# A recommendation tower on one core: the chain of a quarter spread over four steps, and the row scaling moved to GpSimd

## The chip, the cores and the metric

The kernel runs on one core of a Trainium2 chip. The metric is device time in microseconds of one execution. Five engines work side by side, each through its own list of instructions in order, and they meet only in semaphores: PE (TensorE), DVE (VectorE), ACT (ScalarE), POOL (GpSimd) and SP (SyncE, which issues plain DMAs).

## The reference

For each of 2048 samples 26 embedding rows of 64 numbers are fetched by index; they pass a projection with a layer norm, a mix over the 26 features with a second layer norm, the products of all pairs of the results, a linear layer with a third layer norm, and three dense layers:

```
e = stack([tbl_f[ids[:, f]] for f in range(26)])      # 2048 x 26 x 64
x = layer_norm(dense @ Wd.T)                          # 128 numbers a sample
y = layer_norm(einsum('bnd,ed->bne', e, Ws))
y = layer_norm(einsum('bne,pn->bep', y, Wsi))         # 32 vectors a sample
T = concat([x, y]);  Z = einsum('bnd,bmd->bnm', T, T)
z = layer_norm(Z[lower triangle] @ Wl.T)[:384]
h = relu(concat([z, dense]) @ W1 + b1); h = relu(h @ W2 + b2)
out = h @ W3                                          # 2048 x 1
```

## The kernel before

The samples are worked in 16 tiles of 128. The rows of a tile are 13 chunks: a chunk is 128 table rows for the lower 64 samples in its left half, and as many for the upper 64 in its right half. POOL brings each half by one gather (line 549, an indirect DMA of 128 rows); before the two gathers of a chunk it adds the table's first row to the two columns of row numbers (line 545) and waits for that add on the semaphore ids_ready. There are two buffers for the rows, so POOL may be up to two tiles ahead; its only other wait is that the rows of the tile two back have been scaled (rows_scaled, line 537).

The 13 chunks of a tile are four quarters of 4, 3, 3 and 3 chunks; there are 64 quarters. For quarter k the work is a chain over three engines, by functions: turn (PE, transposes the rows) -> keep_turned (ACT, copies them out of PSUM) -> gram_product (PE) -> square_form and row_mean_square (DVE) -> row_root (ACT) -> row_reciprocal (DVE, signals rstd_done) -> scale_rows (DVE) -> mix (PE, weights `wsi_b`) -> keep_high (ACT) -> keep_low (DVE) -> project (PE) -> keep_y (DVE) -> square (ACT) -> y_mean_square (DVE) -> y_root (ACT) -> y_reciprocal and y_scale (DVE, writes `r_vec`) -> interact (PE, 32 pairs of small products) -> keep_z (ACT, into `zs`). When a tile has its four quarters, SP moves zs through HBM into `zd`, and once a tile follow linear (PE), linear_root (ACT), linear_reciprocal (DVE), scale_z (ACT), turn_z (PE), keep_turned_z (ACT), first_layer (PE), relu_1 (ACT), second_layer (PE), relu_2 (ACT), third_layer (PE) and keep_out (ACT).

The order is written out by hand. Each engine walks the steps w = 0, 1, 2, ...; step w holds, on every engine, what the kernel lets run there. Before, step w holds the whole chain of quarter w from turn up to keep_y, and of quarter w - 1 what is behind that; the per-tile work of tile t lies in the steps 4t + 4 to 4t + 11. What comes ahead of the steps (x, folded weights) is called the preparation.

Of the kernel before, what the change touches and what calls it, by code (L numbers as in the profile page):

```python
# [19 lines left out]
I32 = mybir.dt.int32  # L20
# [38 lines left out]
STAGES = QUARTERS + 2 * BANKS  # L59
# [27 lines left out]
def block_rows(k):  # L87
    return PLACES[k][0], PROJ - PLACES[k][1]

# [8 lines left out]
def tower(nc, io):  # L98
    with ExitStack() as ctx:
# [50 lines left out]
        ids = [sb(f"ids{i}", [P, 2 * CHUNKS], I32) for i in range(2)]  # L150
# [35 lines left out]
        ids_seen = sem("ids_seen")  # L186
# [57 lines left out]

        def over_tiles(eng, body):

            body(0, 0, True, True, False, False)  # L250
            body(1, 1, True, True, True, False)
            body(2, 0, True, True, True, True)
            body(3, 1, True, True, True, True)
            with eng.Fori(2, TILES // 2 - 1) as i:
                body(i * 2, 0, True, True, True, True)
                body(i * 2 + 1, 1, True, True, True, True)
            body(TILES - 2, 0, True, True, True, True)
            body(TILES - 1, 1, False, True, True, True)
            body(TILES, 0, False, False, True, True)
            body(TILES + 1, 1, False, False, False, True)  # L260


        @block.vector
        def _(dve):
# [111 lines left out]
            def square_form(k):  # L376
                t, q = divmod(k, BANKS)
                dve.wait_ge(gram_done, k + 1)
                if t:
                    dve.wait_ge(mix_done, min(k - 2, BANKS * t))  # L380
                a, b = GROUPS[q][0], GROUPS[q][-1] + 1
                v.tensor_tensor(scaled[:, a:b, :], bank_g[:, 0:(b - a) * P].rearrange("p (c n) -> p c n", n=P),  # L382
                                rows[t % 2][:, a:b, :], ALU.mult).then_inc(quad_done, 1)

            def row_mean_square(k):
# [5 lines left out]
                v.tensor_reduce(row_var[:, 2 * a:2 * b], scaled[:, a:b, :].rearrange("p c (a d) -> p (c a) d", d=D),  # L391
                                AX_X, ALU.add).then_inc(var_done, 1)

            def row_reciprocal(k):
                t, q = divmod(k, BANKS)
                dve.wait_ge(row_std_done, k + 1)
                if t:
                    dve.wait_ge(rows_scaled, k - 3)
# [3 lines left out]
            def scale_rows(k):  # L402
                t, q = divmod(k, BANKS)
                dve.wait_ge(rstd_done, k + 1)
                dve.wait_ge(var_done, k + 1)
                a, b = GROUPS[q][0], GROUPS[q][-1] + 1
                v.tensor_tensor(scaled[:, a:b, :].rearrange("p c (a d) -> p (c a) d", d=D),  # L407
                                rows[t % 2][:, a:b, :].rearrange("p c (a d) -> p (c a) d", d=D),
                                row_r[:, 2 * a:2 * b].rearrange("p (n o) -> p n o", o=1)
                                .broadcast_to([P, 2 * (b - a), D]), ALU.mult).then_inc(rows_scaled, 1)  # L410
# [53 lines left out]
            for w in range(STAGES):  # L464
                tile, q = divmod(w, BANKS)
                new, old = w < QUARTERS, 1 <= w <= QUARTERS
                if old:
                    y_mean_square(w - 1)
                if new:
                    square_form(w)  # L470
                    row_mean_square(w)
                if old:
                    y_reciprocal(w - 1)
                    y_scale(w - 1, 0)
                if new:
                    row_reciprocal(w)
                    scale_rows(w)
                if old:
                    y_scale(w - 1, 1)
# [6 lines left out]
                if q == 3 and 1 <= tile <= TILES:  # L486
                    linear_reciprocal(tile - 1)
                if new:
                    keep_low(w, 0)
                    keep_low(w, 1)  # L490
                    keep_y(w, 0)
                    keep_y(w, 1)

# [35 lines left out]
        def _(pool):  # L529
            pool.wait_ge(s_ids, 32)  # L530

            def gather(t, par, more, load, inter, top):
                if not load:
                    return
                if top:

                    pool.wait_ge(rows_scaled, len(GROUPS) * (t - 1))

                if top:
                    for g in range(len(GROUPS)):  # L540
                        pool.wait_ge(gathered[par][g], (t - par) * (16 * len(GROUPS[g])))
                for n in range(2 * CHUNKS):
                    c, blk = divmod(n, 2)
                    if blk == 0:
                        nc.gpsimd.tensor_tensor(ids[par][:, n:n + 2], ids_all[:, bass.ds(t * (2 * CHUNKS) + n, 2)],  # L545
                                                row_base[:, n:n + 2], ALU.add).then_inc(ids_ready, 1)
                        pool.wait_ge(ids_ready, t * CHUNKS + c + 1)  # L547
                        pool.sem_inc(ids_seen, 1)  # L548
                    nc.gpsimd.indirect_dma_start(  # L549
                        rows[par][:, c, D * blk:D * (blk + 1)], None, io["table"],  # L550
                        bass.IndirectOffsetOnAxis(ap=ids[par][:, n:n + 1], axis=0)).then_inc(gathered[par][group_of(c)], 16)

            over_tiles(pool, gather)
# [466 lines left out]
```

## Time and profile before

| what | value |
|---|---|
| median of 3 runs | 755.63 us (755.06 to 759.62) |
| the profiled execution's own time | 757.17 us |
| its span in the profile | 755.4 us |
| busy: PE, weight loads | 564.8 us, 432.3 us |
| busy: DVE, ACT, POOL | 501.6 us, 333.6 us, 461.5 us |
| mean granted TensorE clock | 0.939 |

The span runs from the first to the last record of the trace; 1.8 us of the execution's own time lie around it. Busy time counts an instruction from its start to its end on its engine, also where several engines are busy at once, so the columns don't add up to the span. An engine can be what everything waits for without being busy all the time, when its gaps are its own.

### The profile page before, as it was taken

Reading aid. Unit: us, or ns where it says so; the run is one execution under the profiler, and the core shown is the slowest. Engines: PE = TensorE matmul, PEld = TensorE weight load, DVE = VectorE, ACT = ScalarE, POOL = GpSimd, SP = SyncE. Lnnn points to the kernel's source line nnn. Section 1 sums busy time; section 2 is a strip of 40 time slices with the busy share of each in tenths; the row PEclk is TensorE's granted clock in tenths of the full one; section 3 lists DMA queues with packets and bytes.
Section 4 is the critical chain, followed back from the end, with each engine's and each line's share of the span. In section 5 each row is a group of like instructions: output and inputs, shape, how many; then the busy total and the mean of one; then the engine's idle time right before and its main releaser. Section 6 shows DMA issues by size and latency. Waiting matters only on the chain.

```text
span 755.4 us, 18142 instructions
## 1 busy us (share of the span) xinstructions
PE 564.8 (75%) x6783; PEld 432.3 (57%) x6783; DVE 501.6 (66%) x837; ACT 333.6 (44%) x791; POOL 461.5 (61%) x628
## 2 busy tenths in 40 slices
PE   3575867777878787878787786877678687777866
PEld 3443645656566665757575665756465565555544
DVE  3757677777777777777767775676767576767720
ACT  0325434454545445444444443445534444444422
POOL 5666666666666666666666666666666666666200
PEclk9778679999999999999989998899999999999989
DMA  8300020202020211102021201102020110202010
GB/s 300 119 22 20 20 70 20 69 21 68 20 69 20 68 23 50 37 21 70 22 67 22 70 20 45 45 21 68 21 68 20 53 38 22 69 22 67 13 49 0
DMA packets 27202, 36.43 MB, mean 48 GB/s; under 512 B 8917, under 2 KB 17775, under 8 KB 26607
## 3 DMA queue, kind: packets, MB, share of 16 engines
q1 hardware_dynamic: 13808, 21.65, 8.2%
q0 software_dynamic: 13312, 13.66, 8.0%
q8 instruction: 54, 0.88, 0.5%
q14 instruction: 28, 0.23, 0.1%
HBM read 26.09 MB, written 9.18 MB: 47 GB/s over the span
## 4 chain that ended last, share of the span: by engine, by line
POOL 49%; issue 42%; PE 3%; DMA 1%; POOLq 1%; DVE 1%; ACT 1%; SPq 0%; DVEq 0%; ACTq 0%
POOL rows L549 41%; POOL ids L545 7%; PE bank_z L670 1%; DMA zx<-zs 1%; PE bank_d L690 1%; POOLq L547 1%; PE bank_z L701 1%; POOLq L548 0%; PE bank_a L634 0%; DMA rows<-in_table,ids 0%; DMA row_base<-in_row_base 0%; SPq L520 0%; PE bank_z L623 0%; PE bank_z L708 0%; DMA zd<-zx 0%
## 5 line engine op out<-in xcount | busy, mean ns | idle before, releaser
L549 POOL DMA_INDIRECT rows<-in_table,ids x416 | 408.3, 982 | 237.5 <-POOL ids L545 165.9
L417 DVE TENSOR_TENSOR mixed<-bank_a,mixed 64x512 fp32r<-64x512 f32 x128 | 88.1, 689 | 93.9 <-ACT mixed L818 89.2
L818 ACT CAST mixed<-bank_a 64x512 fp32r<-64x512 f32 x128 | 74.3, 581 | 136.1 <-PE bank_a L634 134.5
L634 PE MATMUL bank_a<-wsi_b,scaled 128*128 128x192 f32 (+3 forms) x512 | 91.4, 324 | 47.4 <-DVE scaled L407 47.3
L634 PEld LDWEIGHTS bank_a<-wsi_b,scaled 128*128 128x128 f32 x512 | 79.6, 198 | 79.0 <-DVE scaled L407 78.5
L623 PE MATMUL bank_z<-gram,rows_t 128*128 128x128 f32 x416 | 71.6, 318 | 48.8 <-ACT rows_t L801 48.7
L435 DVE TENSOR_REDUCE y_var<-y_sq 128x32 f32<-128x1024 f32 x64 | 78.1, 1220 | 44.5 <-ACT y_sq L787 44.5
L787 ACT ACTIVATE y_sq<-y 128x512 f32<-128x512 f32 x128 | 80.6, 630 | 60.0 <-DVE y L425 53.3
L623 PEld LDWEIGHTS bank_z<-gram,rows_t 128*128 128x128 f32 x416 | 59.6, 218 | 62.3 <-ACT rows_t L801 62.3
L450 DVE TENSOR_TENSOR r_vec<-y,y_r 128x512 f32<-128x512 f32 x128 | 88.2, 690 | 2.2
L670 PE MATMUL bank_z<-wl,zd 128*128 128x512 f32 x160 | 79.5, 628 | 3.6 <-DMA zd<-zx 3.6
L382 DVE TENSOR_TENSOR scaled<-bank_z,rows 128x512 f32<-128x512 f32 (+1 forms) x64 | 37.8, 591 | 43.9 <-PE bank_z L623 40.4
L643 PE MATMUL bank_b<-mixed,proj_hi 128*128 128x512 f32 x64 | 32.8, 512 | 38.5 <-DVE mixed L417 38.5
L690 PE MATMUL bank_d<-z_t,w 128*128 128x128 f32 x384 | 59.3, 296 | 2.2 <-ACT z_t L862 2.2
L809 ACT ACTIVATE row_std<-row_var,eps 128x8 f32<-128x8 f32 (+1 forms) x64 | 19.2, 300 | 91.4 <-DVE row_var L391 91.4
L657 PE MATMUL bank_z<-r_vec 128*32 128x35 f32 x4096 | 57.9, 203 | 1.0 <-DVE r_vec L450 0.5
L545 POOL TENSOR_TENSOR ids<-ids_all,row_base 128x2 int32<-128x2 int32 x208 | 53.0, 255 | 7.3 <-DMA row_base<-in_row_base 3.1
L690 PEld LDWEIGHTS bank_d<-z_t,w 128*128 128x128 f32 x384 | 54.2, 213 | 2.7 <-issue 2.7
L670 PEld LDWEIGHTS bank_z<-wl,zd 128*128 128x128 f32 x160 | 45.3, 302 | 17.8 <-DMA zd<-zx 3.8
L617 PE MATMUL bank_z<-ident,rows 128*128 128x128 f32 x208 | 35.8, 287 | 25.5 <-DMA rows<-in_table,ids 23.1
L657 PEld LDWEIGHTS bank_z<-r_vec 128*32 128x32 f32 x4096 | 47.9, 111 | 11.7 <-issue 4.8
L617 PEld LDWEIGHTS bank_z<-ident,rows 128*128 128x128 f32 x208 | 25.8, 145 | 41.0 <-DMA rows<-in_table,ids 32.4
(106 smaller groups left out, 755.4 us busy)
## 6 DMA issues: line engine op xcount, KB each, us to landing
zx<-zs SPq DMA_DIRECT2D x16, 560.0 KB, 3.1
rows<-in_table,ids POOLq DMA_INDIRECT x416, 2.4
dense_t<-in_dense_t SPq DMA_DIRECT2D x1, 2048.0 KB, 8.5
wl<-in_wl SPq DMA_DIRECT2D x1, 1280.0 KB, 13.1
w<-in_w SPq DMA_DIRECT2D x1, 1280.0 KB, 16.2
zd<-zx SPq DMA_DIRECT2D x16, 80.0 KB
wsi_b<-in_wsi_b SPq DMA_DIRECT2D x1, 1248.0 KB, 11.2
zd<-zx SPq DMA_DIRECT2D x16, 70.0 KB
```

What stands on the lines that cost most here:

```text
L417: v.tensor_tensor(mixed[other, k % 2, blk, :], bank_m[own, :], mixed[own, k % 2, blk, :].bitcast(F32), ALU.subtract).then_inc(mix_lo, 1)
L435: v.tensor_reduce(y_var[:, k % BANKS, :], y_sq[:, k % 2, :, :].rearrange("e a (s p) -> e (a s) p", p=PROJ), AX_X, ALU.add).then_inc(y_var_ ...
L450: ins = v.tensor_tensor(r_vec[:, quad:quad + SPB // QUAD, :, Y0:PAD], y[:, k % 2, blk, :].rearrange("e (g s p) -> e g s p", g=SPB // QUAD, ...
L545: nc.gpsimd.tensor_tensor(ids[par][:, n:n + 2], ids_all[:, bass.ds(t * (2 * CHUNKS) + n, 2)], row_base[:, n:n + 2], ALU.add).then_inc(ids_ ...
L549: nc.gpsimd.indirect_dma_start(rows[par][:, c, D * blk:D * (blk + 1)], None, io["table"], bass.IndirectOffsetOnAxis(ap=ids[par][:, n:n + 1 ...
L623: mm = pe.matmul(bank_g[:, n * P:(n + 1) * P], rows_t[:, c, :], gram[:], start=True, stop=True)
L634: mm = pe.matmul(bank_m[:, o:o + num * PROJ], scaled[:, c, :], wsi_b[:, w0:w0 + num, :], start=(n == 0), stop=(n == len(wins) - 1), skip_g ...
L657: mm = pe.matmul(bank_i[PROJ * s:PROJ * (s + 1), n * ITEMS:(n + 1) * ITEMS], own[:, Y0:PAD], own, start=True, stop=True)
L670: mm = pe.matmul(bank_l, zd[:, :, s], wl[:, s, :], start=(s == 0), stop=(s == STEPS - 1))
L690: mm = pe.matmul(bank_d[:, k * TILE:(k + 1) * TILE], w1[:, c, k * P:(k + 1) * P], z_t[:, c, :] if c < 3 else dense[c - 3], start=(c == 0), ...
L787: nc.scalar.activation(y_sq[:, k % 2, blk, :], y[:, k % 2, blk, :], ACT.Square).then_inc(y_squared, 1)
L818: nc.scalar.copy(mixed[own, k % 2, blk, :], bank_m[own, :]).then_inc(mix_hi, 1)
```

## The change

The same arithmetic, in another order and partly on another engine:

- POOL scales the rows itself, a chunk at a time (scale_chunk, in place of DVE's scale_rows). In front of the two gathers of chunk i it scales chunk i - 7 (SCALE_LAG = 7) and adds the row numbers of chunk i + 1, not of chunk i. It writes the sums in place, into `ids_all`, and is written out without a loop. Ahead of a quarter's first scaling it waits for rstd_done, and for mix_done of the tile before.
- The squares of square_form have a buffer of their own (`quad`).
- The chain of a quarter is divided over the steps: up to row_reciprocal in step w, mix to project in step w + 2 (LAG_M), keep_y to y_root in w + 3 (LAG_Y), y_reciprocal to keep_z in w + 4 (LAG_R). The per-tile work begins in step 4t + 10 (linear) and ends in step 4t + 17 (keep_out). There are 80 steps instead of 72.
- first_layer is split: the 8 products of the dense features (first_dense) run in step 4t + 11, the 12 of z_t in step 4t + 13. The products themselves, interact among them, are as they were.

```diff
-STAGES = QUARTERS + 2 * BANKS
+STAGES = QUARTERS + 4 * BANKS
+LAG_M, LAG_Y, LAG_R = 2, 3, 4
+LINEAR, DENSE = 10, 11
+ALL_CHUNKS = TILES * CHUNKS
+SCALE_LAG = (CHUNKS + 1) // 2
...
+def tile_of(w, first):
+    return (w - first) // BANKS
+def due(w, first):
+    return (w - first) % BANKS == 0 and 0 <= tile_of(w, first) < TILES
...
@@ gpsimd @@
-                for n in range(2 * CHUNKS):
-                    c, blk = divmod(n, 2)
-                    if blk == 0:
-                        nc.gpsimd.tensor_tensor(ids[par][:, n:n + 2], ids_all[:, bass.ds(t * (2 * CHUNKS) + n, 2)],
-                                                row_base[:, n:n + 2], ALU.add).then_inc(ids_ready, 1)
-                        pool.wait_ge(ids_ready, t * CHUNKS + c + 1)
-                        pool.sem_inc(ids_seen, 1)
-                    nc.gpsimd.indirect_dma_start(
-                        rows[par][:, c, D * blk:D * (blk + 1)], None, io["table"],
...
+            def add_base(m):
+                n = m % (2 * CHUNKS)
+                nc.gpsimd.tensor_tensor(ids_all[:, m:m + 2], ids_all[:, m:m + 2], row_base[:, n:n + 2], ALU.add)\
+                    .then_inc(ids_ready, 1)
+            def scale_chunk(i):
+                t, c = divmod(i, CHUNKS)
+                q = group_of(c)
+                if c == GROUPS[q][0]:
+                    pool.wait_ge(rstd_done, BANKS * t + q + 1)
+                    if t:
+                        pool.wait_ge(mix_done, min(BANKS * (t - 1) + q + 2, BANKS * t))
+                nc.gpsimd.tensor_tensor(scaled[:, c, :].rearrange("p (a d) -> p a d", d=D),
+                                        rows[t % 2][:, c, :].rearrange("p (a d) -> p a d", d=D),
+                                        row_r[:, 2 * c:2 * c + 2].rearrange("p (n o) -> p n o", o=1)
+                                        .broadcast_to([P, 2, D]), ALU.mult).then_inc(rows_scaled, 1)
+            add_base(0)
+            for i in range(ALL_CHUNKS + SCALE_LAG):
+                if i >= SCALE_LAG:
+                    scale_chunk(i - SCALE_LAG)
+                if i < ALL_CHUNKS:
...
+                    if i + 1 < ALL_CHUNKS:
+                        add_base(2 * i + 2)
...
+                    pool.wait_ge(ids_ready, i + 1)
+                    for blk in range(2):
...
@@ tensor @@
+                if w < QUARTERS:
                     turn(w)
+                if LAG_M <= w < QUARTERS + LAG_M:
+                    mix(w - LAG_M)
+                if w < QUARTERS:
                     gram_product(w)
+                if LAG_R <= w < QUARTERS + LAG_R:
+                    interact(w - LAG_R)
...
+                if due(w, LINEAR + 2):
+                    turn_z(tile_of(w, LINEAR + 2))
+                if due(w, LINEAR + 3):
+                    first_layer(tile_of(w, LINEAR + 3))
+                if due(w, LINEAR + 5):
+                    second_layer(tile_of(w, LINEAR + 5))
+                if due(w, LINEAR + 6):
+                    third_layer(tile_of(w, LINEAR + 6))
+                if due(w, LINEAR):
+                    linear(tile_of(w, LINEAR), range(0, 3))
+                if due(w, LINEAR + 1):
+                    linear(tile_of(w, LINEAR + 1), range(3, STEPS))
+                if LAG_M <= w < QUARTERS + LAG_M:
+                    project(w - LAG_M)
+                if due(w, DENSE):
+                    first_dense(tile_of(w, DENSE))
```

Three places show the order. First POOL, anywhere in the middle of a tile, with the semaphores on which an instruction waits. Before:

```order
L545 TENSOR_TENSOR ids<-ids_all,row_base 128x2
L549 DMA rows<-in_table,ids 128x64 [waits ids_ready]
L549 DMA rows<-in_table,ids 128x64
L545 TENSOR_TENSOR ids<-ids_all,row_base 128x2
L549 DMA rows<-in_table,ids 128x64 [waits ids_ready]
L549 DMA rows<-in_table,ids 128x64
```

And now, from the second quarter of the first tile on:

```order
L523 TENSOR_TENSOR scaled<-rows,row_r 128x128
L513 TENSOR_TENSOR ids_all<-ids_all,row_base 128x2
L544 DMA rows<-in_table,ids_all 128x64 [waits ids_ready]
L544 DMA rows<-in_table,ids_all 128x64
L523 TENSOR_TENSOR scaled<-rows,row_r 128x128 [waits rstd_done]
L513 TENSOR_TENSOR ids_all<-ids_all,row_base 128x2
L544 DMA rows<-in_table,ids_all 128x64 [waits ids_ready]
```

A scaling stands in front of each pair of gathers, and the sum for which the first gather of a pair waits is one pair old.

Then DVE, one quarter of three chunks. Before:

```order
L435 TENSOR_REDUCE y_var<-y_sq 128x32
L382 TENSOR_TENSOR scaled<-bank_z,rows 128x384
L391 TENSOR_REDUCE row_var<-scaled 128x6
L442 RECIPROCAL y_r<-y_std 128x32
L450 TENSOR_TENSOR r_vec<-y,y_r 128x16x32
L400 RECIPROCAL row_r<-row_std 128x6
L407 TENSOR_TENSOR scaled<-rows,row_r 128x384
L450 TENSOR_TENSOR r_vec<-y,y_r 128x16x32
L417 TENSOR_TENSOR mixed<-bank_a,mixed 64x512 x2
L425 TENSOR_TENSOR y<-bank_b,y_bias 128x512
L425 TENSOR_TENSOR y<-bank_c,y_bias 128x512
```

And now:

```order
L425 RECIPROCAL y_r<-y_std 128x32
L433 TENSOR_TENSOR r_vec<-y,y_r 128x16x32 x2
L408 TENSOR_TENSOR y<-bank_b,y_bias 128x512
L408 TENSOR_TENSOR y<-bank_c,y_bias 128x512
L375 TENSOR_TENSOR quad<-bank_z,rows 128x384
L384 TENSOR_REDUCE row_var<-quad 128x6
L400 TENSOR_TENSOR mixed<-bank_a,mixed 64x512 x2
L418 TENSOR_REDUCE y_var<-y_sq 128x32
L393 RECIPROCAL row_r<-row_std 128x6
```

The scaling is gone from the list, and the reciprocal of the rows, for which POOL waits, is now the last instruction of the step, behind two differences (L400) and the long sum (L418).

Last PE, at the end of the program. Before, from the last projection to the last interaction (L657):

```order
L643 MATMUL bank_c<-mixed,proj_hi 128x512
L644 MATMUL bank_c<-mixed,proj_lo 128x512
L677 MATMUL bank_z<-ident,z_row 128x128 x3
L690 MATMUL bank_d<-z_t,w 128x128 x3
L690 MATMUL bank_d<-dense_t,w 128x128 x2
L690 MATMUL bank_d<-z_t,w 128x128 x3
L690 MATMUL bank_d<-dense_t,w 128x128 x2
L657 MATMUL bank_z<-r_vec 32x35 x32
```

And now, from the steps 65 to 67:

```order
L688 MATMUL bank_d<-z_t,w 128x128 x12
L636 MATMUL bank_b<-mixed,proj_hi 128x512
L637 MATMUL bank_b<-mixed,proj_lo 128x512
L636 MATMUL bank_c<-mixed,proj_hi 128x512
L637 MATMUL bank_c<-mixed,proj_lo 128x512
L650 MATMUL bank_z<-r_vec 32x35 x32
L663 MATMUL bank_z<-wl,zd 128x512 x3
L650 MATMUL bank_z<-r_vec 32x35 x32
L698 MATMUL bank_z<-h,w 128x128 x8
```

The last projection stands two steps behind the last turn, and the last interaction (the lower L650) four steps behind it, with per-tile work of older tiles in between.

## Rows read from the trace of the kernel before

**Rows 1.** The page: busy time, share of the span, instructions of each engine.

```profile
PE 564.8 (75%) x6783; PEld 432.3 (57%) x6783; DVE 501.6 (66%) x837; ACT 333.6 (44%) x791; POOL 461.5 (61%) x628
```

**Rows 2.** The page: the chain that ended last, by engine.

```profile
POOL 49%; issue 42%; PE 3%; DMA 1%; POOLq 1%; DVE 1%; ACT 1%; SPq 0%; DVEq 0%; ACTq 0%
```

**Rows 3.** The page's costliest groups: count | busy us, mean ns | idle before, releaser.

```profile
L549 POOL DMA_INDIRECT rows<-in_table,ids x416 | 408.3, 982 | 237.5 <-POOL ids L545 165.9
...
L634 PE MATMUL bank_a<-wsi_b,scaled 128*128 128x192 f32 (+3 forms) x512 | 91.4, 324 | 47.4 <-DVE scaled L407 47.3
...
L435 DVE TENSOR_REDUCE y_var<-y_sq 128x32 f32<-128x1024 f32 x64 | 78.1, 1220 | 44.5 <-ACT y_sq L787 44.5
...
L450 DVE TENSOR_TENSOR r_vec<-y,y_r 128x512 f32<-128x512 f32 x128 | 88.2, 690 | 2.2
L670 PE MATMUL bank_z<-wl,zd 128*128 128x512 f32 x160 | 79.5, 628 | 3.6 <-DMA zd<-zx 3.6
...
L690 PE MATMUL bank_d<-z_t,w 128*128 128x128 f32 x384 | 59.3, 296 | 2.2 <-ACT z_t L862 2.2
...
L545 POOL TENSOR_TENSOR ids<-ids_all,row_base 128x2 int32<-128x2 int32 x208 | 53.0, 255 | 7.3 <-DMA row_base<-in_row_base 3.1
```

**Rows 4.** Timeline of POOL: start us, us, instruction, [idle before, releaser].

```profile
412.66 0.94 POOL L549 DMA_INDIRECT rows<-in_table,ids  x1 [0.30 <-issue]
413.63 0.20 POOL L545 TENSOR_TENSOR ids<-ids_all,row_base 128x2 int32<-128x2 int32 x1
414.63 0.96 POOL L549 DMA_INDIRECT rows<-in_table,ids  x1 [0.81 <-POOL ids L545]
415.90 0.95 POOL L549 DMA_INDIRECT rows<-in_table,ids  x1 [0.30 <-issue]
416.87 0.20 POOL L545 TENSOR_TENSOR ids<-ids_all,row_base 128x2 int32<-128x2 int32 x1
```

**Rows 5.** Timeline of POOL later on, an add that took longer.

```profile
507.51 0.69 POOL L545 TENSOR_TENSOR ids<-ids_all,row_base 128x2 int32<-128x2 int32 x1
```

**Rows 6.** Timeline of DVE at the same time.

```profile
507.46 0.69 DVE L450 TENSOR_TENSOR r_vec<-y,y_r 128x512 f32<-128x512 f32 x1
```

**Rows 7.** Timeline of POOL at the start: two of four small memsets.

```profile
0.28 0.10 POOL L1012 MEMSET const-float32-1.0<- 128x1 f32 x1
0.31 0.11 POOL L1012 MEMSET const-bfloat16-1.0<- 128x1 bf16 x1
```

**Rows 8.** Timeline of POOL: the add of chunk 0, and that of chunk 11.

```profile
3.51 0.19 POOL L545 TENSOR_TENSOR ids<-ids_all,row_base 128x2 int32<-128x2 int32 x1 [3.06 <-DMA row_base<-in_row_base]
...
38.37 0.20 POOL L545 TENSOR_TENSOR ids<-ids_all,row_base 128x2 int32<-128x2 int32 x1
```

**Rows 9.** Timeline of DVE: the first reciprocal of the rows.

```profile
38.86 0.20 DVE L400 RECIPROCAL row_r<-row_std 128x8 f32<-128x8 f32 x1 [0.37 <-ACT row_std L809]
```

**Rows 10.** Timeline of a first quarter's chain, up to its reciprocal.

```profile
415.11 0.66 PE L617 MATMUL bank_z<-ident,rows 128*128 128x128 f32 x4 [1.25 <-DMA rows<-in_table,ids]
...
415.80 0.59 ACT L801 COPY rows_t<-bank_z 128x512 f32<-128x512 f32 x1 [0.55 <-PE bank_z L617]
...
416.44 1.16 PE L623 MATMUL bank_z<-gram,rows_t 128*128 128x128 f32 x8 [0.35 <-ACT rows_t L801]
...
417.64 0.69 DVE L382 TENSOR_TENSOR scaled<-bank_z,rows 128x512 f32<-128x512 f32 x1 [1.13 <-PE bank_z L623]
...
419.95 0.20 DVE L400 RECIPROCAL row_r<-row_std 128x8 f32<-128x8 f32 x1
```

**Rows 11.** Timeline of POOL: the last gather.

```profile
705.57 0.94 POOL L549 DMA_INDIRECT rows<-in_table,ids  x1 [0.30 <-issue]
```

**Rows 12.** Timeline of the end: last zs, last linear, last relu_1.

```profile
723.73 0.39 ACT L825 COPY zs<-bank_z 128x280 f32<-128x280 f32 x1 [2.72 <-PE bank_z L657]
...
733.04 3.79 PE L670 MATMUL bank_z<-wl,zd 128*128 128x512 f32 x4 [3.64 <-DMA zd<-zx]
...
748.72 1.14 ACT L869 ACTIVATE h<-bank_d,b 128x128 f32<-128x128 f32 x4 [4.88 <-PE bank_d L690]
```

More of the change, by code:

```diff
@@ L147, in tower @@
         sum_x = sb("sum_x", [P, B])
-        ids = [sb(f"ids{i}", [P, 2 * CHUNKS], I32) for i in range(2)]
+        quad = sb("quad", [P, 4, 2 * D])
         rows = [sb(f"rows{i}", [P, CHUNKS, 2 * D]) for i in range(2)]
@@ L243, in tower @@
         block = ctx.enter_context(nc.Block())
[L245 to L260, printed above, removed]
         @block.vector
@@ L485, in _ @@
                     top_weights()
[L486 to L492, printed above, removed]
         @block.sync
@@ L730, in _ @@
                     fold_bl()
-                if top and q == 0:
-                    first_layer(tile - 2, range(0, 2))
-                if top and q == 1:
-                    first_layer(tile - 2, range(2, 4))
-                if 1 <= tile <= TILES and q == 2:
-                    linear(tile - 1, range(0, 2))
-                if 1 <= tile <= TILES and q == 3:
-                    linear(tile - 1, range(2, STEPS))
-                if new:
-                    mix(w)
-                if old:
-                    interact(w - 1)
-                if new:
-                    project(w)
+                if due(w, LINEAR + 2):
+                    turn_z(tile_of(w, LINEAR + 2))
[9 more added lines that the diff above has]
+                    linear(tile_of(w, LINEAR + 1), range(3, STEPS))
+                if LAG_M <= w < QUARTERS + LAG_M:
+                    project(w - LAG_M)
+                if due(w, DENSE):
+                    first_dense(tile_of(w, DENSE))
         @block.scalar
@@ L886, in _ @@
             for w in range(STAGES):
[L887 to L899 removed]
+                if w < QUARTERS:
+                    keep_turned(w)
+                if LAG_M <= w < QUARTERS + LAG_M:
+                    keep_high(w - LAG_M, 0)
+                if LAG_Y <= w < QUARTERS + LAG_Y:
+                    square(w - LAG_Y, 0)
+                if LAG_M <= w < QUARTERS + LAG_M:
+                    keep_high(w - LAG_M, 1)
+                if LAG_Y <= w < QUARTERS + LAG_Y:
+                    square(w - LAG_Y, 1)
+                if due(w, LINEAR + 4):
+                    relu_1(tile_of(w, LINEAR + 4))
+                if due(w, LINEAR + 6):
+                    relu_2(tile_of(w, LINEAR + 6))
+                if due(w, LINEAR + 7):
+                    keep_out(tile_of(w, LINEAR + 7))
+                if w < QUARTERS:
                     row_root(w)
+                if due(w, LINEAR + 2):
+                    scale_z(tile_of(w, LINEAR + 2))
                 if w < 4:
```

155 lines of the change are left out of this document (61 added, 94 removed).

## The prediction

> **What bounds the kernel now.** I read the chain that ended last first [rows 2]: 49% of it is POOL and 42% is "issue", time in which the engine on the chain waits for nothing that the profile shows. The busy times seem to contradict that, with PE at 75% and POOL at 61% [rows 1], so the second view is POOL's own timeline [rows 4]. It has one pattern. Add 0.20 us, a gap of 0.81, a gather of 0.96, a gap of 0.30, a gather of 0.95, and 0.03 later the next add. From add to add this is 416.87 - 413.63 = 3.24 us, and no other engine's work appears as its releaser. It holds from the first add at 3.51 [rows 8] to the end of the last gather at 706.51 [rows 11]: 703.0 us for 208 chunks, 3.38 us each. The 0.14 us above the clean period are mostly collisions: the add at 507.51 took 0.69 instead of 0.20 and ended with the DVE instruction that had begun 0.05 earlier and reads two operands from SBUF [rows 5, 6], and adds and gathers have means of 0.255 and 0.982 [rows 3]. So POOL sets 703 us of the span, 49 us behind its last gather are the drain of the chain, and the other engines follow (PE 564.8/64 = 8.8 us a quarter against POOL's 3.25 x 3.38 = 11.0).
>
> Taking work from DVE or shortening a quarter's chain therefore buys nothing by itself. Three things count: POOL's period, when POOL starts to be held by others, and the drain.
>
> **POOL's period.** The change adds a scaling of 128 elements per partition to each pair of gathers, and takes the wait on the fresh add out of the path.
> - Gather to gather stays 415.90 - 414.63 = 1.27, and second gather to the next instruction 0.97 [rows 4].
> - The scaling: no row shows POOL at work on more than 2 elements. That costs 0.20, the lower bound. DVE spends 690 ns on 512 elements [rows 3], 0.17 for 128. POOL at three times that is 0.20 + 0.51 = 0.71, the upper bound. I take one and a half times, 0.20 + 0.26 = 0.46, since POOL must bring two operands for each element. The Trainium skill (GPSIMD Engine Reference, Performance versus the Vector engine) gives 4497 ns for an add of 2048 fp32 elements; worked out for 128 that is an estimate of 0.28 on top of the 0.20, so 0.48, and by it the sum would be 4 us longer.
> - The add behind it: 0.20 alone, but two small POOL instructions start 0.03 apart though each lasts 0.10 [rows 7], so part of it lies beside the scaling's end. I take 0.17, between 0.10 and 0.23.
> - The gap ahead of the first gather: 0.81 now, behind an add that it waits for; 0.30 between two gathers, which wait for nothing. Behind an add that is not waited for I take 0.30, as the gap seems to be what a gather needs once POOL is free, while the rest of the preparation runs beside the work ahead. Bounds 0.03 (all of it hidden behind scaling and add) and 0.81.
> Clean: 1.27 + 0.97 + 0.46 + 0.17 + 0.30 = 3.17 us. Collisions: of the DVE instructions that block POOL a quarter keeps two of 0.69 and loses the scaling of about 0.59, so 70% of the time, 0.14 x 0.7 = 0.10. The longer stay of POOL in SBUF speaks for a little more, and the loop that is gone for a little less. **Period 3.27 us** against 3.38.
>
> **The start.** Before, POOL runs ahead of everyone in the first tiles, and its add of chunk 11 is at 38.37 [rows 8]. Now the scaling of chunk 0 stands in front of the gathers of chunk 7 and waits for the first reciprocal, which ends at 39.06 [rows 9]; nothing ahead of it in the preparation is changed. POOL has its 7 chunks by 3.51 + 7 x 3.24 = 26 us at the latest and then stands still. Queued behind that wait are all further gathers. So from 39.06 on there are 201 chunks to gather, where before 197 were left at 38.37: four more, 13 us. I add 2 us for one later wait of that kind, while PE works at a lower granted clock around 80 us. The last gather ends at 39.1 + 201 x 3.27 + 2 = 698 us, 8 us earlier than before.
>
> **The drain.** Let L be the landing of the last rows, 1.5 us after the gather's end (413.60 to 415.11 [rows 4, 10]). Before, zs of the last quarter is kept at 724.12, 17.6 us after the gather [rows 12]. Now it needs steps 63 to 67. I walk them with these costs: mix 91.4/64 = 1.43, the long sum 1.22, 0.69 for each DVE instruction of 512, linear 0.50 a product of two passes when the clock is up (3 steps 3.0), 12 products of the first layer 2.7, 0.59 to 1.16 for copy and gram [rows 3, 10]; a projection pair takes 1.8, an interaction 1.0, the second layer 2.0. Step 63 holds PE until L + 11.9 (turn, mix, gram, interaction, second layer, linear, projection, dense part). Step 64: mix of quarter 62, and its projection to L + 17.1. Step 65: mix of 63, interaction, 12 products of the first layer, projection of 63 to L + 24.8. Then y of 63, its squares, the long sum, the root, two scalings to L + 30, interaction to L + 31.1, zs at L + 31.5, which is 33 us after the gather instead of 17.6. From there the end took 31.3 us (755.4 - 724.1), and should now take 29: the DMAs hide older tiles' work, linear's 5 steps run at the full clock rather than with 0.95 us a pass [rows 12], and 12 instead of 20 products stand behind z_t, but 16 passes of the second layer of tile 14 now lie between linear's two halves (2 us). Together 62 us against 49, **13 us more**.
>
> **The sum.** Span 698 + 62 = 760 us against 755.4; own time 762, against 757.2. The profiled execution lay 1.5 us above the median, so the forecast is **761 us** as a median. The two gains and losses nearly cancel: 0.11 us for some 200 chunks (22 us) against 13 + 2 at the start and 13 in the drain. With the other costs as they are, the period from which the change pays is 3.25 us.
>
> What is hidden and costs nothing: DVE is free of 0.59 us a quarter, and nobody waited for it. PE keeps its products; per tile it has 35 us of work for POOL's 42.5. If POOL were under 2.7 us a chunk (8.8/3.25), PE would be next. The wait on mix_done looks at a step that ended some 7 chunks before. The instructions that POOL's waits hold up are the gathers themselves, which is the risk below.
>
> **Rivals.**
> - *The gap vanishes.* The preparation of the first gather (0.76 to 0.81) fits beside scaling and add (0.63), so the gap is 0.03 and the period 3.00: 201 x 0.27 = 54 us less, 707 us. For it speaks that the memsets show POOL taking instructions before the last has ended [rows 7]; against it that between two gathers the gap is there although the first lasts 0.96. The Trainium skill (GPSIMD Engine Reference, Instruction dispatch) says that a Pool core starts the next instruction as soon as it has finished its share of the last; rows 7 agree, and by that rule this case would be the likelier one.
> - *The gap stays at 0.81*, as the cost of any gather behind another kind of instruction. Period 3.78, 863 us. That all 208 such gaps come behind a wait leaves it open.
> - *The scaling is slow*, 0.71: period 3.52, 811 us.
> - *POOL's new wait becomes the bound, and the kernel slower.* A tile's first quarter has 4 chunks, and its first scaling comes three chunks after its last gather, 3 x 3.27 = 9.8 us. In that time lie landing 1.5, turn 0.66, mix 1.43 (now ahead of gram), gram 1.16, square and sum 1.4, two differences 1.4, the long sum 1.2, reciprocal 0.2 [rows 3, 10], with gaps 9.1. It decides at 0.7 us of delay anywhere in that chain; each us beyond costs 16 us over the tiles, so at 1 us beyond 777 us. A faster period makes it tighter: at 3.0 it is 9.0 against 9.1. For the other quarters there are four chunks' time.
> - *The change moves nothing*, as some other loop (SP's moves, PE's step with linear, second layer and dense part, 11.9 us in the time of 4 chunks, 13) sets the pace: near 755.
>
> **How the numbers follow.** My case has 0.42; with the scaling at 0.37 to 0.55 it spreads from 743 to 779, of which I give 0.08 to below 748, 0.16 to within 1% and 0.18 to above 763. The vanished gap 0.24, all faster. The slow scaling 0.10, the wait 0.09 and the gap of 0.81 0.07, all slower but 0.02 of the wait's. Nothing moves 0.08, within 1%. So faster 0.08 + 0.24 + 0.02 = 0.34 (a wait together with a vanished gap), same 0.24, slower 0.42. One per cent, 7.6 us, is about what a measurement of this kernel can tell from none. Both signs hold much, so the range is wide: from 706 (the vanished gap) to 811 (the slow scaling); the likeliest case's own range is 743 to 779.
>
> **What would show it.** In POOL's timeline: the scaling's length (0.46), the gap ahead of a pair's first gather (0.30), the period (3.27), and no releaser from DVE ahead of a scaling save the first, near 39 us. The last gather's end near 698 and zs of the last quarter 33 us later. If POOL shows idle time before scalings with the reciprocal as releaser, once a tile, the fourth rival is right. The forecast is wrong in its core if POOL's period leaves 3.1 to 3.45.

## The result, and the profile after

The changed kernel takes 735.81 us (median of 10 runs, 732.64 to 738.88) against 756.63 us (median of 10, 753.83 to 759.62): a ratio of 0.972, with a 95% interval of 0.970 to 0.975. It is 2.8% faster, where 761 us and no measurable change were forecast. The time lies inside the stated range, 706 to 811 us, but on the other side of no change. The profiled execution took 740.59 us, 4.8 us above the median; its mean granted clock of 0.880 is the lowest of the twelve executions, the others have 0.883 to 0.902.

The page of the changed kernel, busy time and the chain that ended last by engine, answers to [rows 1, 2]:

```profile
PE 559.8 (76%) x6783; PEld 470.6 (64%) x6783; DVE 466.6 (63%) x773; ACT 327.8 (44%) x791; POOL 542.2 (73%) x836
...
POOL 64%; issue 19%; PE 8%; DMA 4%; DVE 3%; ACT 1%; SPq 1%; POOLq 1%; DVEq 0%; ACTq 0%
```

POOL is still what the end hangs on. The "issue" share of that chain fell from 42% to 19%, and 11% of the span went into the scaling. The costliest groups of POOL answer to those in [rows 3]:

```profile
L544 POOL DMA_INDIRECT rows<-in_table,ids_all x416 | 415.0, 998 | 95.3 <-issue 67.5
...
L523 POOL TENSOR_TENSOR scaled<-rows,row_r 128x128 f32<-128x128 f32 x208 | 88.7, 427 | 45.5 <-DVE row_r L393 41.9
...
L513 POOL TENSOR_TENSOR ids_all<-ids_all,row_base 128x2 int32<-128x2 int32 x208 | 48.3, 232 | 3.3 <-DMA row_base<-in_row_base 3.1
```

The idle time ahead of gathers fell from 237.5 us to 95.3; a new 45.5 stands ahead of the scalings, nearly all of it waits for DVE's row reciprocal. POOL's timeline, which answers to [rows 4], shows one pair of gathers to the next and a tile's first scaling at the end:

```profile
401.95 0.41 POOL L523 TENSOR_TENSOR scaled<-rows,row_r 128x128 f32<-128x128 f32 x1
402.31 0.20 POOL L513 TENSOR_TENSOR ids_all<-ids_all,row_base 128x2 int32<-128x2 int32 x1
402.66 0.98 POOL L544 DMA_INDIRECT rows<-in_table,ids_all  x1 [0.15 <-POOL ids_all L513]
403.95 0.94 POOL L544 DMA_INDIRECT rows<-in_table,ids_all  x1 [0.30 <-issue]
404.91 0.41 POOL L523 TENSOR_TENSOR scaled<-rows,row_r 128x128 f32<-128x128 f32 x1
...
412.06 0.40 POOL L523 TENSOR_TENSOR scaled<-rows,row_r 128x128 f32<-128x128 f32 x1 [1.25 <-DVE row_r L393]
```

The clean period is 404.91 - 401.95 = 2.96 us. The gap ahead of a pair's first gather went from 0.81 to 0.15. The add begins 0.05 us before the scaling has ended. The 1.25 us ahead of the last row is the wait that comes once a tile. Its chain, the timeline of all engines in the same 11 us, answers to [rows 10]:

```profile
403.48 0.66 PE L610 MATMUL bank_z<-ident,rows 128*128 128x128 f32 x4 [2.85 <-DMA rows<-in_table,ids_all]
403.97 1.98 PE L627 MATMUL bank_a<-wsi_b,scaled 128*128 128x96 f32 x8
...
405.74 1.92 PE L616 MATMUL bank_z<-gram,rows_t 128*128 128x128 f32 x8
...
407.69 0.69 DVE L375 TENSOR_TENSOR quad<-bank_z,rows 128x512 f32<-128x512 f32 x1 [6.87 <-PE bank_z L616]
...
409.21 1.41 DVE L400 TENSOR_TENSOR mixed<-bank_a,mixed 64x512 fp32r<-64x512 f32 x2
...
410.65 1.22 DVE L418 TENSOR_REDUCE y_var<-y_sq 128x32 f32<-128x1024 f32 x1
...
411.78 0.19 DVE L393 RECIPROCAL row_r<-row_std 128x8 f32<-128x8 f32 x1
```

PE had stood idle for 2.85 us, and the mix and gram behind that took 1.98 and 1.92 us, where [rows 10] have 1.16 for the gram. The reason stands in the granted clock of three stretches (us, busy time of each engine, PEclk, DMA share, GB/s):

```profile
402.00:403.40 1.40, 0.00 (x0) 0.00 (x0) 0.00 (x0) 0.00 (x0) 1.25 (x3) 1.00 0.14 23
403.40:404.40 1.00, 0.92 (x8) 0.92 (x9) 0.00 (x0) 0.23 (x1) 0.70 (x2) 0.98 0.06 12
404.40:407.66 3.26, 3.26 (x18) 3.04 (x20) 0.00 (x0) 2.01 (x4) 2.78 (x5) 0.50 0.11 26
```

About 1 us after PE began again its granted clock was 0.50, the lower of its two levels (1.2 GHz), until the gram was done. In the kernel before it was 1.00 over the gram of [rows 10]. The mean granted clock of the whole run is 0.88 after and 0.94 before. Start and end, first from POOL's timeline, then from that of all engines, answer to [rows 8, 9, 11, 12]:

```profile
39.85 0.40 POOL L523 TENSOR_TENSOR scaled<-rows,row_r 128x128 f32<-128x128 f32 x1 [16.27 <-DVE row_r L393]
...
676.15 0.94 POOL L544 DMA_INDIRECT rows<-in_table,ids_all  x1 [0.30 <-issue]
...
709.60 0.39 ACT L819 COPY zs<-bank_z 128x280 f32<-128x280 f32 x1 [2.66 <-PE bank_z L650]
...
719.56 1.14 ACT L863 ACTIVATE h<-bank_d,b 128x128 f32<-128x128 f32 x4 [2.28 <-PE bank_d L688]
```

The last gather ends at 677.09 us, 29 us earlier than before. The drain behind it is 61.6 us (738.7 - 677.1) instead of 48.9. The difference is the gain: 29.4 - 12.7 = 16.7 us of span. (The medians lie 20.8 us apart; the rest is mainly how far the profiled execution lay above its median.)

### The profile page after: what moved, and what is told of

The parts are those of the page before. It is cut to its first block, busy times and chain, and to the rows that moved or that the text cites. A ratio compares the mean times of both kernels' runs of the same rounds, so it can differ in the third digit from the quotient of the medians.

```text
span 738.7 us, 17930 instructions
## 1 busy us (share of the span) xinstructions
PE 559.8 (76%) x6783; PEld 470.6 (64%) x6783; DVE 466.6 (63%) x773; ACT 327.8 (44%) x791; POOL 542.2 (73%) x836
## 4 chain that ended last, share of the span: by engine, by line
POOL 64%; issue 19%; PE 8%; DMA 4%; DVE 3%; ACT 1%; SPq 1%; POOLq 1%; DVEq 0%; ACTq 0%
POOL rows L544 48%; POOL scaled L523 11%; POOL ids_all L513 5%; PE bank_a L627 2%; DMA rows<-in_table,ids_all 2%; DMA wsi_b<-in_wsi_b 2%; PE bank_z L663 1%; PE bank_z L698 1%; PE bank_z L610 1%; PE bank_d L688 1%; PE bank_z L616 1%; POOLq L541 1%; DVE x_t L327 0%; SPq L480 0%; DVE wsi_b L307 0%
## 5 line engine op out<-in xcount | busy, mean ns | idle before, releaser
L544 POOL DMA_INDIRECT rows<-in_table,ids_all x416 | 415.0, 998 | 95.3 <-issue 67.5
L375 DVE TENSOR_TENSOR quad<-bank_z,rows 128x512 f32<-128x512 f32 (+1 forms) x64 | 37.6, 588 | 187.3 <-PE bank_z L616 187.2
L523 POOL TENSOR_TENSOR scaled<-rows,row_r 128x128 f32<-128x128 f32 x208 | 88.7, 427 | 45.5 <-DVE row_r L393 41.9
L795 ACT COPY rows_t<-bank_z 128x512 f32<-128x512 f32 (+1 forms) x64 | 32.4, 506 | 188.8 <-PE bank_z L610 188.7
L627 PE MATMUL bank_a<-wsi_b,scaled 128*128 128x192 f32 (+3 forms) x512 | 112.4, 380 | 0.0
L627 PEld LDWEIGHTS bank_a<-wsi_b,scaled 128*128 128x128 f32 x512 | 106.7, 252 | 0.2
L400 DVE TENSOR_TENSOR mixed<-bank_a,mixed 64x512 fp32r<-64x512 f32 x128 | 88.1, 688 | 8.1 <-ACT mixed L812 4.2
L418 DVE TENSOR_REDUCE y_var<-y_sq 128x32 f32<-128x1024 f32 x64 | 78.1, 1220 | 2.6 <-ACT y_sq L781 0.7
L616 PEld LDWEIGHTS bank_z<-gram,rows_t 128*128 128x128 f32 x416 | 71.0, 252 | 2.9 <-ACT rows_t L795 2.9
L650 PE MATMUL bank_z<-r_vec 128*32 128x35 f32 x4096 | 59.6, 212 | 3.5 <-DVE r_vec L433 2.9
L650 PEld LDWEIGHTS bank_z<-r_vec 128*32 128x32 f32 x4096 | 50.3, 121 | 16.1 <-issue 10.3
L787 ACT ACTIVATE y_std<-y_var,eps 128x32 f32<-128x32 f32 x64 | 20.6, 322 | 84.2 <-DVE y_var L418 84.2
L513 POOL TENSOR_TENSOR ids_all<-ids_all,row_base 128x2 int32<-128x2 int32 x208 | 48.3, 232 | 3.3 <-DMA row_base<-in_row_base 3.1
L688 PE MATMUL bank_d<-z_t,w 128*128 128x128 f32 x384 | 47.1, 279 | 0.1
```

Source lines behind the costliest of these rows:

```text
L400: v.tensor_tensor(mixed[other, k % 2, blk, :], bank_m[own, :], mixed[own, k % 2, blk, :].bitcast(F32), ALU.subtract).then_inc(mix_lo, 1)
L418: v.tensor_reduce(y_var[:, k % BANKS, :], y_sq[:, k % 2, :, :].rearrange("e a (s p) -> e (a s) p", p=PROJ), AX_X, ALU.add).then_inc(y_var_ ...
L513: nc.gpsimd.tensor_tensor(ids_all[:, m:m + 2], ids_all[:, m:m + 2], row_base[:, n:n + 2], ALU.add)\
L523: nc.gpsimd.tensor_tensor(scaled[:, c, :].rearrange("p (a d) -> p a d", d=D), rows[t % 2][:, c, :].rearrange("p (a d) -> p a d", d=D), row ...
L544: nc.gpsimd.indirect_dma_start(rows[t % 2][:, c, D * blk:D * (blk + 1)], None, io["table"], bass.IndirectOffsetOnAxis(ap=ids_all[:, m:m + ...
L616: mm = pe.matmul(bank_g[:, n * P:(n + 1) * P], rows_t[:, c, :], gram[:], start=True, stop=True)
```

## The experiments

Nine kernels were run, each timed in 3 rounds against the kernel before on the same chip (756.6 to 757.1 us there). The first four ask what the change's parts do alone.

**Only the add, one chunk ahead.** On the kernel before, POOL's part was written out:

```diff
-                        nc.gpsimd.tensor_tensor(ids[par][:, n:n + 2], ids_all[:, bass.ds(...)], ...)
-                        pool.wait_ge(ids_ready, t * CHUNKS + c + 1)
-                        pool.sem_inc(ids_seen, 1)
+                if i + 1 < TILES * CHUNKS:
+                    add_base(2 * i + 2)
+                pool.wait_ge(ids_ready, i + 1)
```

With the add's place two more things went: the loop, and the semaphore instruction on ids_seen that stood between the add and its gather.

> The kernel before with one thing of the change: POOL adds the row numbers one chunk ahead, in place and written out; everything else, DVE's scaling too, is as before. Theory A (a gather's preparation of about 0.75 us runs beside whatever POOL does after the last gather): with only the 0.20 us add to hide it, the gap ahead of a pair's first gather is 0.5 us, POOL's clean period 3.0 and the time near 755 - 208 x 0.24 = 705 us. Theory B (a gather comes 0.15 us behind any instruction that it doesn't wait for): gap 0.15, period 2.6, and no longer POOL but the chain of one quarter in one step, some 9.5 to 10 us from its turn to its last projection, sets the pace: 680 to 700 us with POOL waiting at tile starts. Rival (the add's place matters little, and the time was won by the divided chain): above 745 us.

739.24 us, ratio 0.978 (0.974 to 0.982): about as much as the whole change. The gap is 0.15 with only a 0.20 us add in front, so theory A is out and B holds for the gap:

```profile
301.49 0.96 POOL L549 DMA_INDIRECT rows<-in_table,ids_all  x1 [0.15 <-POOL ids_all L534]
```

POOL is no longer the bound; the two largest waits of POOL show what is:

```profile
POOL ids_all L534 <- DVE scaled L407: 81.0, 14, 7.9
POOL rows L549 <- issue: 63.7, 209, 0.3
```

In 14 tiles POOL waits 81 us for rows of the tile two back to be scaled. By the chain that ended last, PE has 46% of the span and POOL none: the undivided chain of its four quarters takes 40.3 to 41 us a tile, measured from one such wait to the next, and that was slower than theory B's 680 to 700 us supposed.

**DVE scales, all else as in the change.** POOL's scale_chunk is gone, DVE scales a whole quarter right behind its reciprocal, and the waits on rows_scaled count quarters again:

```diff
-                if i >= SCALE_LAG:
-                    scale_chunk(i - SCALE_LAG)
...
                     row_reciprocal(w)
+                    scale_rows(w)
```

> The changed kernel with the scaling of the rows given back to DVE, a quarter at a time, behind the row reciprocal; the divided chain and the add one chunk ahead stay. POOL no longer waits for the reciprocal except for free buffers. Theory A (preparation hidden beside what POOL does): gap 0.5, period 3.0, as with POOL's scaling, which was free; what goes is the 16 us at the start and the 1.4 us a tile: about 736 - 12 - 20 = 700 us. Theory B (gap 0.15 always): period 2.6, PE with 8.8 us of work a quarter becomes the bound, 660 to 690 us.

626.61 us, ratio 0.828 (0.825 to 0.832): 109 us faster than the change, and below even theory B's range, which had PE as the bound. POOL's timeline:

```profile
302.57 0.21 POOL L525 TENSOR_TENSOR ids_all<-ids_all,row_base 128x2 int32<-128x2 int32 x1
302.94 0.96 POOL L542 DMA_INDIRECT rows<-in_table,ids_all  x1 [0.15 <-POOL ids_all L525]
304.20 0.94 POOL L542 DMA_INDIRECT rows<-in_table,ids_all  x1 [0.30 <-issue]
305.17 0.60 POOL L525 TENSOR_TENSOR ids_all<-ids_all,row_base 128x2 int32<-128x2 int32 x1
```

The page's chain that ended last, by engine:

```profile
POOL 73%; issue 17%; PE 6%; ACT 1%; POOLq 1%; DVE 1%; DMA 1%; SPq 0%; DVEq 0%; ACTq 0%
```

The clean period is about 2.58 to 2.60 us and the mean (562.87 - 3.55)/208 = 2.69, so POOL and not PE still sets the pace. Against the change, whose last gather ends 114 us later, this splits up: 16 us of start (POOL turns to its eighth chunk at 39.85 in the change and at 23.86 here), and 201 x (3.17 - 2.68) = 98 us of period, of which about 0.37 a chunk is the scaling and 0.10 the waits for the reciprocal.

**The row reciprocal earlier.** In the changed kernel:

```diff
                     keep_low(w - LAG_M, 0)
+                if w < QUARTERS:
+                    row_reciprocal(w)
                     keep_low(w - LAG_M, 1)
...
                     y_mean_square(w - LAG_Y)
-                if w < QUARTERS:
-                    row_reciprocal(w)
```

> The changed kernel with the row reciprocal of a step moved ahead of the second difference and the long sum on DVE, some 1.9 us earlier. If POOL's wait for the first reciprocal of a tile (0.8 to 2.0 us, 19.8 us in 14 tiles) is part of the time, it goes down to about nothing and the time falls by 15 to 20 us, to 716 to 721 us. If those waits only took the place of later ones (the pace set elsewhere), the time stays at 733 to 738 us and POOL's idle time appears at another place.

722.41 us, ratio to the kernel before 0.956 (0.952 to 0.961), 13 us less than the change. POOL's waits for the reciprocal:

```profile
POOL scaled L524 <- DVE row_r L393: 21.4, 4, 16.0
```

Of 41.9 us in 16 waits are left the one at the start (16.0), the one in the drain (5.1) and 0.4 us between them. So these waits were part of the time; the gain of the medians was just short of what was expected, 15 to 20 us.

**The add back at its gathers.** In the changed kernel:

```diff
-                    if i + 1 < ALL_CHUNKS:
-                        add_base(2 * i + 2)
+                    add_base(2 * i)
```

> The changed kernel with the add of row numbers put back to the gathers that need it: scaling of chunk i - 7, add of chunk i, wait on that add, two gathers. If the wait on the fresh add is what costs 0.81 instead of 0.15, the gap is 0.8 again, the period 3.6 and the time 735 + 201 x 0.65 = 865 us, less the 20 us of waits for the reciprocal, which a slower POOL hides: 845 us. If the gap shrank only because a scaling stands ahead, the gap stays near 0.15 and the time near 736 us.

845.16 us, ratio 1.118 (1.113 to 1.123). POOL's timeline:

```profile
307.36 0.19 POOL L513 TENSOR_TENSOR ids_all<-ids_all,row_base 128x2 int32<-128x2 int32 x1
308.35 0.98 POOL L542 DMA_INDIRECT rows<-in_table,ids_all  x1 [0.80 <-POOL ids_all L513]
```

The gap is back at 0.76 to 0.81 (once 1.06) in 14 of the 16 tiles; in the first two it is 0.27, for a reason that comes below. The add's place is worth 109 us in this kernel, and the scaling in front does not shrink the gap.

**Only the divided chain.** DVE scales, and the add stands at its gathers (the edits of the second and the fourth experiment together).

> The divided chain alone: the changed kernel with DVE scaling the rows and POOL adding the row numbers right before the gathers that need them, as in the kernel before. If POOL's order of add and gathers is what sets the pace, its period is 3.24 clean and 3.35 to 3.38 with collisions, as before; last gather at 703 to 708 us, and behind it the longer drain of 60 instead of 49 us: 765 to 770 us, so slower than before. If the divided chain gives something by itself, below 750 us.

746.23 us, ratio 0.988 (0.984 to 0.992). That is far from 765 to 770 us. It lies below the 750 named for a gain of the divided chain by itself, but came about in another way, through POOL's own period. The last gather ends at 681.72 instead of 706.51, since POOL's mean period is 3.26 instead of 3.38. Of that 25 us, adds that are held up less by DVE (mean 0.219 instead of 0.255 us) give some 7. The rest is in the gaps: 26 of the 208 are 0.27 us, in the two first tiles and nowhere else; the others are 0.76 to 0.82. In the first two tiles POOL needs no wait for a free buffer, so nothing but the wait on ids_ready stands between add and gather, and the gather instruction carries it. Behind tile 1 a wait on rows_scaled comes with it, and the wait on ids_ready (line 537) has a record of its own in POOL's queue, 182 times, which is once for every chunk from tile 2 on. The changed kernel has the same 182 records (its line 541), with a sum that has been ready for a pair of gathers:

```profile
L537 POOLq EVENT_SEMAPHORE  x182: 17/17/43, 78.0 to 678.8; - x182
...
L541 POOLq EVENT_SEMAPHORE  x182: 17/17/43, 97.1 to 671.9; - x182
```

There every gap is 0.13 to 0.18 us. So it seemed that neither the fresh sum nor the lone wait costs 0.8 us, but the two together: a wait that is an instruction by itself and still has an add to wait for. Two kernels test that.

**The wait on the gather itself, kernel before.** As in the first experiment, but with the add of chunk i right in front of the gathers of chunk i; the only wait between is the one that the gather carries.

```diff
-                if i + 1 < TILES * CHUNKS:
-                    add_base(2 * i + 2)
+                add_base(2 * i)
                 pool.wait_ge(ids_ready, i + 1)
```

> The kernel before, with POOL's part written out and the add of a chunk still right in front of the gathers that need it, but with nothing between add and gather except the one wait on ids_ready, so that the gather instruction carries it itself (no semaphore instruction of its own behind the wait). In the kernel with only the divided chain the 26 gaps of this form are 0.27 us, the others, where a wait stands by itself, 0.77 to 0.80. If the form of the wait is what costs, the gap is 0.27, the period 2.7 clean, POOL runs ahead and waits at tile starts for the scaled rows, and the time is that of the kernel with the add one chunk ahead, 735 to 745 us. If the fresh add is what costs and those 26 gaps are a matter of the first two tiles, the gap goes back to 0.8 behind tile 1 and the time stays at 750 to 757 us.

738.76 us, ratio 0.977 (0.974 to 0.980). POOL's timeline:

```profile
304.41 0.20 POOL L534 TENSOR_TENSOR ids_all<-ids_all,row_base 128x2 int32<-128x2 int32 x1
304.88 1.31 POOL L547 DMA_INDIRECT rows<-in_table,ids_all  x1 [0.27 <-POOL ids_all L534]
```

All 208 gaps are 0.26 to 0.28 us, and the time is that of the kernel with the add ahead. So in the first experiment, too, the add's place was not needed for the gain. The loop and the separate buffer for the sums went as well here; the next kernel changes the place of the waits alone.

**The same in the divided chain.** In the kernel with only the divided chain, the waits for free buffers stand ahead of the add:

```diff
-                    add_base(2 * i)
                     if t >= 2:
...
                         pool.wait_ge(rows_scaled, BANKS * (t - 2) + q + 1)
+                    add_base(2 * i)
                     pool.wait_ge(ids_ready, i + 1)
```

> The kernel with only the divided chain (746 us), with the waits for free buffers moved ahead of the add, so that between add and gather only the wait on ids_ready is left and the gather carries it. By the form of the wait: gap 0.27 in all tiles, period 2.72 clean and 2.8 with collisions, last gather at 586 us, drain 60: 647 us. By the fresh add: gap 0.8 in 14 of 16 tiles and 746 us as it was.

656.33 us, ratio 0.866 (0.861 to 0.871), 90 us less by the place of one line:

```profile
304.04 0.20 POOL L525 TENSOR_TENSOR ids_all<-ids_all,row_base 128x2 int32<-128x2 int32 x1
304.51 0.96 POOL L540 DMA_INDIRECT rows<-in_table,ids_all  x1 [0.27 <-POOL ids_all L525]
```

The sum has 208 x (3.26 - 2.84) = 87 us for the period, with 2.84 = (593.03 - 3.29)/208. The last gather ends 7 us later than the 586 expected, as collisions take 0.12 us a chunk and not 0.08, and the drain takes 61.6 us.

Two more follow the way that the second experiment points.

**All row numbers in one add.** DVE scales, divided chain:

```diff
-            add_base(0)
+            nc.gpsimd.tensor_tensor(ids_all[:].rearrange("p (t n) -> p t n", n=2 * CHUNKS),
+                                    ids_all[:].rearrange("p (t n) -> p t n", n=2 * CHUNKS),
+                                    row_base[:].rearrange("p (o n) -> p o n", o=1)
+                                    .broadcast_to([P, TILES, 2 * CHUNKS]), ALU.add).then_inc(ids_ready, 1)
+            pool.wait_ge(ids_ready, 1)
...
-                        add_base(2 * i + 2)
-                    pool.wait_ge(ids_ready, i + 1)
```

> The kernel with the divided chain and DVE's scaling (627 us), with all row numbers added by one POOL instruction at the start (416 columns, some 1 us) instead of one small add a chunk. Gather to gather is 1.26 with nothing between, against 0.94 + 0.03 + 0.20 + 0.15 = 1.32 across the add: 0.06 a chunk, and the adds' collisions go too, some 0.04: period 2.59 instead of 2.69, 20 us less, 605 to 610 us. If PE, with 8.0 to 8.8 us of work in a quarter of 3.25 x 2.59 = 8.4 us, is by now the bound, 618 to 627 us and PE in the chain that ended last.

614.45 us, ratio 0.813 (0.810 to 0.816). 12 us less than with the adds, between the two expectations: the last gather ends at 550.69, mean period 2.63 instead of 2.69. The chain that ended last is mixed now:

```profile
POOL 36%; PE 24%; issue 18%; DVE 14%; ACT 4%; DMA 2%; SPq 1%; DVEq 0%; POOLq 0%; ACTq 0%
```

**Lags one step shorter.** On top of that:

```diff
-LAG_M, LAG_Y, LAG_R = 2, 3, 4
-LINEAR, DENSE = 10, 11
+LAG_M, LAG_Y, LAG_R = 1, 2, 3
+LINEAR, DENSE = 9, 10
```

> As e6_one_add, with the lags one step shorter: mix to project one step behind the rows, the rest and the per-tile work one step earlier than in the change. The drain behind the last gather (60 us) should lose one step of it, some 6 us. If POOL stays the bound nothing else changes: 600 us. If the shorter distance brings waits back into the step (mix waits for a scaling of the step before), the steady part grows and the time is above that of e6_one_add.

607.38 us, ratio 0.802 (0.800 to 0.805): 7 us less, all in the drain (605.6 - 550.03 = 55.6 instead of 61.7 us), with the last gather where it was. It is the fastest kernel here, 17% faster than the change. The chain that ended last now has PE ahead:

```profile
PE 29%; DVE 22%; POOL 21%; issue 18%; ACT 5%; DMA 3%; SPq 1%; DVEq 1%; ACTq 0%; POOLq 0%
```

Put together, by the place of the add and its wait, and with the chain divided or not:

| | chain of a quarter in one step | chain divided |
|---|---|---|
| add with a wait of its own | 756.6 us (before) | 746.2 us |
| add at its gathers, which carry the wait | 738.8 us | 656.3 us |
| add one chunk ahead | 739.2 us | 626.6 us |
| and POOL scaling the rows | not run | 735.8 us (the change) |

Neither part does much alone, since behind each stands the other: POOL's mean period of 3.38 us, 44 us a tile, hid the undivided chain, which would allow 41, and the chain hid what POOL gained. Together they give 130 us. POOL's scaling takes 109 of it back. The right column also holds the smaller parts of the change (the buffer `quad`, the waits for free buffers by quarter instead of by tile, the split first layer); none of them was run by itself, so what the lags alone give is not shown.

## Why the prediction was wrong

The reading of the bound was right: POOL's own sequence set the time before and sets it after. So were the wait at the start and the drain's walk. The terms, as predicted and as measured:

| term | predicted | measured |
|---|---|---|
| gather to gather, and on to the scaling | 1.27 + 0.97 | 1.29 + 0.96 us |
| scaling and add, to the add's end | 0.63 | 0.56 us |
| gap ahead of a pair's first gather | 0.30 | 0.15 us |
| clean period | 3.17 | 2.96 us |
| collisions, per chunk | 0.10 | 0.11 us |
| waits for the reciprocal behind the first | 2 us in all | 19.8 us in 14 waits |
| first scaling | 39.1 | 39.85 us |
| last gather ends | 698 | 677.1 us |
| from there to zs, and on to the end | 33 + 29 | 32.9 + 28.7 us |
| span | 760 | 738.7 us |

**The step that failed** is "POOL's period", and in it the gap: behind an add that it does not wait for, a gather starts after 0.15 us, not the 0.30 that stands between two gathers. That is 0.15 of the 0.21 us by which the clean period is shorter; the other 0.07, less 0.01 in the gathers, is the scaling at 0.41 instead of 0.46 and the add's overlap. With the collisions 0.01 above, 201 x 0.20 = 40 us less than forecast. The prediction had a rival for a shorter gap (0.03 us, chance 0.24) and argued against it with the gap between two gathers, which is a thing of two gathers and says nothing on one behind an add. With the period from which the change pays put at 3.25 us, and the forecast at 3.27, such an error of a term decides the sign.

**A second term was too small.** The fourth rival, POOL's new wait, came true beside the gain: 1.4 us a tile, 20 us in all, where 2 were allowed. Its sum of the chain was 9.1 us and it took 10.0 (401.93, the end of the gather, to 411.97), against the 8.9 us of three periods. Mix and gram account for more than the difference, 1.98 and 1.92 us against 1.43 and 1.16; the rest of the chain was 0.4 us shorter than summed. The prediction took their costs from rows with a granted clock of 1.00. In all 14 tiles with such a wait PE had stood idle for 2.6 to 6.7 us ahead of the turn, and the mean granted clock from there to the gram's end was 0.50 to 0.68. The trace before already had this in 4 of its tiles, which [rows 10] don't show: there PE had been idle for 1.7 to 4.1 us, the clock was 0.50 to 0.63, and the gram took 2.07 or 2.08 us. In another tile the clock stayed at 1.00 behind 1.86 us of idle time. That a faster period makes this wait tighter was said; it wasn't carried into the sum. The reciprocal moved ahead (722.4 us) shows that the wait was real time.

The two errors and the first scaling's 0.8 us add up to -40 + 18 + 1 = -21 us, which is what lies between 760 and 738.7. The median lies another 4 us below the forecast, as the profiled execution was 4.8 us above it where 1.5 had been allowed.

**The start and the drain held** to within 1 us each: 16.3 us of idle time ahead of the first scaling, and 61.6 us behind the last gather. The collisions held as well: the mean period of 3.17 us is 2.96, 0.10 of waits and 0.11 of collisions.

**What was not seen at all** is that the sentence "Taking work from DVE or shortening a quarter's chain therefore buys nothing by itself" was only true of a slow POOL. The divided chain is what lets POOL's shorter period count, and it has room down to 2.6 us; the scaling on POOL then costs 109 us, though it costs DVE only 0.59 us a quarter that it has.

**The price of the wait** is open in its mechanism. Shown, by the kernels of 746.2 and 656.3 us, is that with the same add a gather starts 0.27 us behind it if the gather carries the wait itself, and 0.76 to 0.82 if that wait is an instruction by itself. A lone wait for a sum that is already there leaves the gap at 0.13 to 0.18. In the kernel before it was a semaphore instruction behind the wait that stood alone, at 0.80 us and more; that this is the same cost is likely, but was not separated from the loop. That the difference is preparation of the gather which a pending wait holds up fits all these gaps, but was only argued.

The Trainium skill (GPSIMD Engine Reference, Performance versus the Vector engine) gives 4497 ns for an add of 2048 elements, from which an estimate of 0.48 us for the scaling of 128 was worked out; the trace has 0.41. The Trainium skill's rule (GPSIMD Engine Reference, Instruction dispatch) that a Pool core starts the next instruction when its share of the last is done agrees with the add that begins 0.05 us before the scaling's end; the gap, which by that rule seemed likelier to vanish, is 0.15.

## What to carry to other kernels

Read the bounding engine's gaps as closely as its busy time, and ask of each gap which instruction would have to stand ahead of it for it to vanish: moving one line, so that no lone wait stood behind a fresh add, was worth 90 us here. A duration read from one row holds at the clock of that row, so look at it where the engine has been idle, too. Before work is given to the engine whose own sequence is the bound, compare it with leaving that work on an engine that has room; two limits that hide each other show in neither change alone, so run the parts of a change one by one and together. When a forecast lies within one term's uncertainty of no change, measure that term first.

## What the runs showed of the hardware

- A gather on POOL starts 0.30 us behind another gather, 0.15 us behind a small add that it doesn't wait for, 0.27 us behind one for which it waits by itself, and 0.76 to 0.82 us behind one if the wait is an instruction of its own and the add is still to finish.
- POOL multiplies 128 x 128 fp32 numbers with a broadcast operand in 0.41 us; an integer add of 128 x 2 took 0.20 us and one of 128 x 416 took 0.98 us.
- In the changed kernel the 15 adds that began while DVE ran the product into `r_vec`, which has both operands in SBUF, took 0.64 us on average instead of 0.20, and the 16 such scalings 0.59 instead of 0.41. The 29 adds that began while DVE ran the sum into `y`, with one operand in PSUM, took 0.20.
- In the tile shown, behind 2.85 us in which PE stood idle, the granted clock fell to 0.50 about 1 us after PE began again, and the 8 passes of the gram took 1.92 us instead of 1.16. The mean granted clock was 0.85 to 0.88 in the three kernels with the divided chain and a slow POOL (845.2, 746.2 and 735.8 us), 0.95 in that with 626.6 us.
